# A mixture-of-experts layer with the two experts of a tile on alternate partitions, its share broadcasts to match, and a new order of the strands

## What was changed

Partition p of a tile of the 16-expert layer now belongs to expert p mod 2 of the pair instead of expert p div 64. The broadcast that fills `cr` therefore reads the two rows in turn 64 times, with 64 as the outer dimension of its source, where it read one row 64 times and then the other, with 2 as the outer dimension. Its size and the destination stay. The columns of the gate and up weights and the rows of the down weights are permuted on the host to match. All five strings of `ORDER` are replaced by others; of these only the first line of the SyncE string is shown.

```diff
@@ -52,120 +52,120 @@
 
 ORDER = {
     "sp": (
-        "M1S17M1S47M1S27F4S4F3S1F1M1F1S14P1S1P2S1P1S3P1S2P1S11M1S13A1S6F6S4F2S2F1S7M1S3P1S2P5S2F4S2F2S2F3S4F1S1F3S1F3A1"
...
+        "M1S23M1S41M1S25F4S2F2S2F1S2F1S1F1M1S11P2S2P1S2P1S2P1S2P1S13M1S13A1S6F6S2F1S2F1S2F1S6M1S4P6F1S4F5S2F3S6F4S2F5S2"
...
@@ -1655,7 +1655,7 @@
                             m = load_of(j, i)
                             if m >= NC:
                                 eng.wait_ge(*share_free(m - NC))
-                            src = (shares[2 * i - 2:2 * i, :].unsqueeze(1).broadcast_to([2, 64, T]) if two
+                            src = (shares[2 * i - 2:2 * i, :].unsqueeze(0).broadcast_to([64, 2, T]) if two
                                    else shares[i - 1:i, :].broadcast_to([128, T]))
                             dma(cr[m % NC][:, :], src).then_inc(s_cr[m % NC], 16)
                             yield
@@ -1722,9 +1722,8 @@
         c[p + "al"], c[p + "dd"], c[p + "op"] = halves(i[q + "A_log"]), halves(i[q + "D"]), halves(i[q + "out_proj"].T)
     c["lng"], c["lnb"] = i["L1_attn_ln_g"][:, None], i["L1_attn_ln_b"][:, None]
     c["l2r"] = i["L2_ffn_Wr"]
-    c["l2g"] = i["L2_ffn_Wg"].transpose(1, 0, 2).reshape(128, 1024)
-    c["l2u"] = i["L2_ffn_Wu"].transpose(1, 0, 2).reshape(128, 1024)
-    c["l2d"] = i["L2_ffn_Wd"].reshape(8, 128, 128).transpose(1, 0, 2).reshape(128, 1024)
+    c["l2g"], c["l2u"] = (i[f"L2_ffn_W{n}"].reshape(8, 2, 128, 64).transpose(2, 0, 3, 1).reshape(128, 1024) for n in "gu")
+    c["l2d"] = i["L2_ffn_Wd"].reshape(8, 2, 64, 128).transpose(2, 1, 0, 3).reshape(128, 1024)
     c["sg"], c["su"], c["sd"] = i["L2_ffn_Sg"], i["L2_ffn_Su"], i["L2_ffn_Sd"]
     c["a2q"], c["a2k"], c["a2v"] = i["L2_attn_Wq"].T, i["L2_attn_Wkv"][0:128].T, i["L2_attn_Wkv"][128:256].T
     c["a2o"] = i["L2_attn_Wo"].T
```

More of the change, by code:

```diff
@@ L59 @@
-        "4F1S2F1S2F8S4A1S8P1S2P3S6F1S2F3S1P2F1M1F1S5F3S1F1S7F4S2F1A1F2S2F1S2F1S10P2M1P2S2F1S2F3P2F2S4F1S2F2S6F9S2A1S8P2"
-        "S2P2S6F4S1F1P1F1P1F11A1F2P4F8P2F10A1P2F6P2F4P2F18A1P6A1F20"
+        "M1S23M1S41M1S25F4S2F2S2F1S2F1S1F1M1S11P2S2P1S2P1S2P1S2P1S13M1S13A1S6F6S2F1S2F1S2F1S6M1S4P6F1S4F5S2F3S6F4S2F5S2"
+        "A1S6P1S2P1S2P2S2M1S8P2S6F6S2F1A1F2S14P1M1P3S2F1S1F3S1P2F2S4F2S2F1S4F9S4A1S4P2S2F4S2P2S8P2S1M1S1F1S2F1S2F1S1F2S"
+        "1F2S6F6S2A1F2S2F1S10P2M1P2S2F1S2F4P2S4F2S2F2S4F4S2F5S2A1S8P2S2P2S4F1S2F3S2P1S1P1M1F1S3F1S2F2S1F1S1F2S4F7A1S2F1"
@@ L61 @@
+        "S2F1S8M1S2P4S4F4S2P2F2S2F2S2F1S4F8S2F1S2A1S4P1S2P1F4S2P2S2F1S2F1S6P1S2P1S1M1F1S3F1S2F1S1F1S5A1F1S2F4S2F2S2F1S2"
+        "F1S6P2S2P2S2F1P1F3P1F1S2F1S1F2M1S3F1S2F4S2F5S2A1S6P3S1P1S3F2S2F2S6P2S5M1F1S3F3S2F1S1F1S7F4S2A1F2S2F1S2F1S2F1S8"
+        "P2S1P2F1S2F4M1F1P2F1S5F1S1F1S7F4S2F5S2A1S4P1S2P1F4S2P2S2F2S5P2F11A1F2P4F9P2F9A1P2F8P2F2P2F17A1F1P6A1F20"
     ),
     "pe": (
-        "L23M1L1M1L1M1L1M1L2M1L1M1L1M2L1M1L3M3L1M2L5M1L6M1L1M1L1M2L3M1L1M1L1M2L1M1L3M3F1M1F1M1F21L1F3M1F2M1F3M1F6M1L1M1"
@@ L64 @@
[L64 to L92, removed]
+        "L23M1L1M1L1M1L1M1L2M1L1M1L1M2L1M3L1M1L3M2L5M1L6M1L1M1L1M1L1M1L2M3L2M2L1M1L1M2L2F1M1F1M1F24L1F2M1F1M1F2M1F6L2M1"
@@ new lines @@
+        "L1M1L5A1L1A2L3A2L1A1L1M1A2L2A1M1L1M1A1L1M1A1M1A2M1A1M2A4M1A2M1A3M1A1L1A1L1M1A1L1A1M1A1L1A1L1F1A1M1F1A1L1A1M1F2"
+        "A1F1L1F1L2F1A1F1A2L1A1F2A7F1A4F2A2F1A2F2A2F1A2F2A2F1A2F2A3F1A3F2A6F1A2F2A2F1A4F2A2F1A2F2A2F2A4F1A2L1A2L1A2M1A1"
+        "L1M1L1A1L1F1M1F1L1F2L1F1L1F2A1L1A1L1F1A1F2A1L1F1A1L1F2A1M1A3F1A1L1F2A1L1F1A1F2A1F1A1L1F2A1L1F1A1F2A1F1A1F4A1M1"
+        "F1A1F1A2F1A1M1F1A1M2F1A2F1A5F1A1F7A1L1M1L1A1M1A4L1A3L1A3L1A2L1A2L1A10L1A4L1A2M1A8M1A4M1A6L1A2L1A4M1A2L1A2M1A2L"
+        "1A3L1M1A4M1A1M1A1L1A1F1A1L1F1A1M1A1F2A1M1L1A1L1F1A1F1A1F1A1F1A1L1A1F1A1F1A4F1A1F2A2F1A1F1A1F1A1F1A1F2A1F1A2F2A"
@@ new lines @@
+        "1F1A1F5A1F1A2F2A4F1A4F2A2F2A4F1A2L1A2F1L1A2F1A10L1A1L1A1L1A2F2M1A10F1A2L1A2F1A2F1A2F1A2L1A2F1A2F1A1F1A2F2M1A2M"
+        "1A1L1F1A1L1F2A1L1A1F1A1F2A1F1A1L1F2A1L1F1A1F2A2F1A1F2A1F2A1L1A1F1A1F1A1L1F1A1L1M1A2F1A1F1A1L1A1F1A3F1A1F1A1F1A"
+        "1F2A1F1M1A1F2L1F1L1F1M1A1L1M1L1M1F1A1L1A2L1A6L1A12F1A2L1A2F1M1A6M1A2L1A31M3F1A1F1A3F1M1A1F1A1F1M1F1A1F1A1M1F1A"
+        "1L1A1L1A1L1M1A1L1M1A1L1A2F1A1M1F1A1L1A1M1A1F2A1F1A1L1F1A1F1A1L1F1A1L1A1F2A2F1A1F2A1F1A1F2A1L1F1A1F2A1F1A1F6A3F"
+        "2A1F1A3F2A2F1A2F2A3F2A5F1A4L1A2F1L1A2F1A6M1L1A2L1A2L1A2F2A4L1A2M1A2L1F1A2F1A2F1A2F1A2M1A2F1A2F1A2L1A3L1A2L1F1A"
@@ new lines @@
+        "1F2A1F1A1L1F2A1L1F1A1F2A1L1F1A1F3A1L1F2A1L1F1A1L1F2A1F2A2F1A1F1A1F1A4F1A1F1A1M1A1F1A3M1A1F1A1F2A1F2A2F1A1F2M1A"
+        "1L1F1M1L1F1M1A1L1A4L1A4L1A4L1A2L1A2F1A14M1A2M1L1A1L1A9F1A4F1A16L1M1A1L1M2F2A1L1A2F1A1F1M1A1F1M1F2A3M1F1A1L1M1A"
+        "1L1A1M1A3F1A1M1F1A1L1A1M1F2A2F1A1F1A1L1F1A1F1A1L2A2F2A1F1A1F2A1F1L1A1F2A1F1A1F2A1F1A1F2A1F3A1F1A2F2A4F1A2F2A2F"
+        "1A3F2A1F2A8F1A2L1A2F1L1A2F1A4L1M1L1A2F1L1A2F1M1A10L1A2M1F1A2F1A2F1A2F1A2F1A2F1A2L1A1F1A2F2A1L1F1A1L1F2A1L1F1A1"
+        "F2A1F1A1L1F2A1L1F1A1F2A1L1F1A1F2A1L1F2A1L1F1A1F1A1F1A1L1A1F1A2F1A1F1A5F1A1F1A1F1A1F2A1F1A1F1A1F1A1L1A1F1M1A1L1"
@@ new lines @@
+        "F1A1M1L1A1F1L1A4L1A2L1A2M1A2L1A6F1A8F1L1A6L1A2M1A4M1A2F1A2M1A4M1A2F1A2L1A2L1A6L1A11M2F1A1F1M1F1A1F3A1L2A3M1A2M"
+        "1A1L1A1M1A1L1A2M1L1A1L1M1A4F1A1M1F1A1M1A1F2A2F1A1F1A1L1F1A1F1A2F2A1F1A1F5A1F1A2F1A2F2A2F2A2F1A2F2A2F1A2F2A4F1A"
+        "2F2A4F1A2F2A2F2A4F1L1F1A1L1A1F1A2L1A2L1F1A1L1A3F1A10L1F1A2F1A2F1A2L1A2F1A2F2A1F2A1F2A1L1F2A1L1F1A1L1F2A1M1F1A1"
+        "L1M1F2A1L1F1A1F2A1L1F1A1M1F2A1L1F2A2F1A1L1F1A1F1A1L1A1F1A1F1A1F1A4F1A1F1A1F2A1F1A1F1A1F1A1F1A2L1A1F1A1L1F1A1L1"
+        "M1L1F1A1M1L1A4L1A6L1A6M1A8F1A6F1A2M1A6M1A10M1A2M1A15M1A1M1F1A1M1F1A1F2A2F2M1F1A1F1A1M1A4M1A1M1A1M1A3F1A1M1F1A1"
@@ new lines @@
+        "M1A2F2A3F1A1F1A1F1A1F1A2F2A1F1A1F2A1F3A1F4A3F2A2F1A2F2A2F1A2F2A3F1A3F2A2F1A2F2A2F2A4F1A2L1A2F1L1A2F1L1A2L1A2F2"
+        "L1A4F1A4F1A2F1A2F1A2F1A2F1A2F1A2F1A2M1A2F1A1F1A2F2M1A1M1A1F1A1F2A1F1A1F2A1F1A1F2A1F1A1F2A1F2A3F1A1F1A1M1F1A1M1"
+        "A2F1A1F1A1F1A4F1A1F1A1F1A1F2A1F1A1F1A1F1A1L1A1F1A1L1F1M1A1L1F1M1L1A1L1A4L1A4L1A2F1A10F1A16F1A2F1A25F2M1F1A2M1F"
+        "2M1F1A1M1A3F1A1F1A2F2A2F1A1F1A1F1A1F1A3F1A1F1A4F1A1F2A1F1A2F2A1F1A1F1A1F1A1F1A2F2A1F1A1F5A1F1A2F2A2F1A2F2A2F2A"
+        "2F1A2L1A2F1L1A2F1A2L1A2L1A2L1A2F2A8F3A2F1A2F1A2F1A2F1A2F1A2F1A2F1A2F1A2F1A2F1A2F1A2F1A2F1A2F1A2F1A1F3A1F1A1F1A"
@@ L93 @@
+        "1F1A1F1A1F1A1F1A1F1A1F1A3F1A5F1A1F1A7F1A1F1A1F1A1F1A1F1A1F1A1F1A1F1A1L1A1F1L1F1A1L1F1L1A1L1A2L1A2L1A2F1A10F1A8"
+        "F1A4F1A2F1A2F4A14F1A18F1A1F1A2F2A1F1A1F2A1F1A1F2A1F1A1F2A1F1A1F2A1F1A1F2A1F1A1F2A1F1A1F2A1F1A1F2A1F2A2F1A1F1A1"
+        "F1A3F1A1F1A1F1A3F2A1F5A3F1A2L1A2L1A2L1A2L1A2L1A2L1A2L1A49F1A1F1A31F1A1F1A6F1A2F1A2F1A2F1A2F1A2F1A2F1A2F1A2F1A4"
+        "2F13"
     ),
     "dve": (
-        "L16M1L1M10L1M6L1S2M1S1M2S4M1S3M1S3M3L1S1M1S3M1S4M2S3M1S4M1S3L1S3L1S4L1S1L1S18M2S2M1S4M1S20L1S5L1S6L1S1L1S1L2S2"
@@ L96 @@
[L96 to L115, removed]
@@ L116 @@
-        "1A4F1A2S1A6M1A2L1S1A2S1A3M3A3L1S2A2F1A2F1A2F2A2F1A2L1F1A2L1A2L1S1A3F1A2F5A3F1A2L1S1F1A2F1A3F1S1A1F1S1F1S1F1S2F"
-        "1S1F1S1F1S2F1S1F1S1F1S2F1S1F1S2F1S1F1S2F1S2M6S2L1M1F1M1A1F4S1L1M1L2F1L1F1S3F1S1M1F1S2F1S1F1S3F1S3F1S1F1S1F1S2A"
-        "1S1A1M1A2S1F1A2L1F1A2S1M1S1F1A2M1F1A2S1M1S1F1A2L1F1A2F1A2F1S1A4F1A2S1A2L1A2S1F1A2L1F1A1F1A1F1A3F1A3L2S1M1A2L1A"
-        "2S1L1A2S1A4S1A4M1A2S1A2F1A2S1A2M1A2S1A2S1A2S1A1L1S1A1M1S3F1S7F1S1L1S1L2S1L2S2L1S2F2S3M1S2A1S2F1S2M1S3M1S1M2S1M"
-        "2S1M2S2M1S1M1S3A1S1M2S2M1A1M1S1A13M2S2F1A2M1A2S1M1A5S2A6M1A6S1A3M3A3S1A2S2A1F1A2F1A1F2A2S1F1A2S1F1A4S1A2F1A2F5"
@@ L121 @@
-        "A2F1A2S1M1F1A2F1A1S1F1S1F1A1S1F1S1F1S2F1S1F1S2F1S1F1S2F2S2F1M1F1S2F1S1F1S1M3F1S2M3S1M1S3L1M1A1F1S2L1F1L2F1L1F2"
-        "S1F1S1M1S4F1M1S2F2S1M1S1F1S1F1S2A1F1S1A1S1F1A2S1M1S1F1A2F1A2S1F1A2F1A2S1F1A2S1F1A2S1M1F1S1M1F1A2S1F1A2S1F1A4S1"
-        "A2F1A2S1A2S1A2M1F1A2S1F3A1F1A3S2A6S1A2M1A10S1A4S1A2S1A5F1S1A1S4L1S5F1S3F1S1L5S1L1S2F1S4F1A1S3F1S16M1S1A1S1M1A5"
-        "M1F1A5M3A7F1A2F1A1F2A3F1A2F1A6F1A3F1A2F2A3F2A2F1A5F1A3F1A3F1A2F1A3F1A3F1A3F1A3F1A1F9L1F1L1F1L3F5A1F10A1F1A1F1A"
-        "2F1A2F1A3F1A3F1A4F1A10F1A2F1A2F1A2F1A3F1A29F1A4L1F5L6A1F1A6F1A2F5A2F1A2F1A2F1A2F1A2F1A2F2A2F1A2F1A2F2A2F1A2F1A"
@@ L126 @@
-        "2F2A2F1A2F1A4F1A8F1A2F4A18F1L7A68F1A1F5A3F6"
+        "L16M1L1M10L1M6L1S2M1S1M2S4M1S3M1S4M1S3M1S4M1S3M1S4M1S3L1M1S4M2S2M1S1L1S4L1S3L1S1L1S11M2S2M1S4M1S17L1S6L1S5L1S2"
+        "L1S1L1S1L1S2L1S2L1S5M1S1L1S1M1S2M9S4L1M6S1L1M1S2M1S4L1M1S5M3S2L1S3M3F1S1F3S2F1S1M1S1F1S2M2S1F1S1F5S2F1S3F1S2F1"
+        "S1F1S1M1F1S2F1S1L1F1S1F1S2F1S1M1F1S1L1M1F1M1L1F1S1F1S1M1F1S1F1S3M1F1S2F1M1S1M1S1F1S4M2S1L1S1M1S4M1S1L1S1L2S1L1"
+        "S7L1S4A2S1A1S2L1S1A1S3A2S1A2S1L1S1A1L2S1A5L1S2L1S1A1S1L1S2A3S3M1S1A3M1S2M7S1A2M2S1A3S3M1S2M2A1M1S1A2S1A5M2S2A3"
@@ new lines @@
+        "M1S1A3M1A2S1A2S1A2S1L1A2S1M1A2S1A2L1A4S1M3A2S1L1A2S1A2F1A2F1A1F2A1L1F1S2F1S1L3S2F1L1S1F5S3F1S2F1S1F1S1M1F1S1F1"
+        "S2F1M1F1S2F1S1F1S1M3A1S2M1F1S1F1S1F1S2F1S1M1F1S1F1S2F1M1F1S2F1S2M2S2L1A1S1M1S1A1S1L1S1L2S1L1F1S2F5M1L1M1F1S1M1"
+        "S1A2S1F1A2L1S1F1A2S1F1A2S1M2F1A2S1A6F1A2L1F1A2S1L1F1A2F1A2L1F1A2L1S1F1A2L1S1F1A2F1A2L1F1A2S1F1A2S1M1F1S2F1S1A2"
```

(17 more changed lines are left out.)

87 lines of the change are left out of this document (46 added, 41 removed).

## What the kernel has to compute

```python
def _L2_ffn_ref(x, Wr, Wg, Wu, Wd, Sg, Su, Sd):
    E, K, F = (16, 2, 64)
    shared = jax.nn.silu(xf @ Sg) * (xf @ Su) @ Sd
    probs = jax.nn.softmax(xf @ Wr, axis=-1)
    topk_p, topk_i = jax.lax.top_k(probs, K)
    cw = jnp.zeros((T, n_exp), x.dtype).at[jnp.arange(T)[:, None], topk_i].add(topk_p)

    def step(acc, ew):
        wg, wu, wd, c = ew
        y = jax.nn.silu(xf @ wg) * (xf @ wu) @ wd
        return (acc + y * c[:, None], None)
    routed, _ = jax.lax.scan(step, jnp.zeros_like(xf), (Wg, Wu, Wd, cw.T))
    return (routed + shared).reshape(b, s, d)

...
x = x + 0.5 * _L2_ffn_ref(_layernorm(x, axis=-1), L2_ffn_Wr, ...)
x = x + _L2_attn_ref(_layernorm(x, axis=-1), L2_attn_Wq, L2_attn_Wkv, L2_attn_Wo)
x = x + 0.5 * _L2_ffn_ref(_layernorm(x, axis=-1), L2_ffn_Wr, ...)
```

## Where the time went without the edit

| what | before |
|---|---|
| time, median of 3 runs | 3597.24 us (3592.97 to 3602.08) |
| the profiled execution | 3590.76 us, span 3589.0 us |
| busy PE / DVE / ACT / POOL | 2713.3 / 2618.9 / 1682.7 / 1696.2 us |
| share of the span | 76% / 73% / 47% / 47% |
| chain that ended last, by engine | PE 39%; DVE 28%; issue 11%; ACT 9%; DMA 6%; POOL 5%; SPq 3% |
| of it, waits for the share broadcasts | DMA cr<-shares 4% |

### One profiled run, no edit

One profiled execution on the slowest core, in us unless ns is written; L12 is line 12 of the kernel. 1 busy time (PEld: TensorE's weight loads), 2 busy tenths in 40 slices (PEclk: granted clock), 3 DMA queues, 4 the chain that ended last, 5 costly groups with the idle time before them and its releaser, 6 DMA issues.

```text
span 3589.0 us, 31663 instructions
## 1 busy us (share of the span) xinstructions
PE 2713.3 (76%) x8594; PEld 871.9 (24%) x8594; DVE 2618.9 (73%) x3818; ACT 1682.7 (47%) x2908; POOL 1696.2 (47%) x1349
## 2 busy tenths in 40 slices
...
DMA packets 158881, 253.22 MB, mean 71 GB/s; under 512 B 18928, under 2 KB 56688, under 8 KB 158448
## 3 DMA queue, kind: packets, MB, share of 16 engines
...
...
## 4 chain that ended last, share of the span: by engine, by line
PE 39%; DVE 28%; issue 11%; ACT 9%; DMA 6%; POOL 5%; SPq 3%; DVEq 0%; POOLq 0%; ACTq 0%
PE ps L466 39%; DVE rh L1194 6%; DVE nmx L1115 5%; DMA cr<-shares 4%; DVE xib L1173 3%; ACT ps L1487 2%; DVE xif L1173 2%; SPq L1642 2%; DMA Qs<-cTN 2%; ACT tN L1434 2%; POOL rb L1543 1%; POOL tF L1557 1%; DVE rh L1200 1%; DVE hA L867 1%; ACT L1231 1%
## 5 line engine op out<-in xcount | busy, mean ns | idle before, releaser
L1194 DVE TENSOR_TENSOR_SCAN rh<-ps,rb 128x512 f32<-128x512 f32 x512 | 622.9, 1217 | 105.8 <-ACT ps L1487 102.5
L1115 DVE TENSOR_REDUCE nmx<-ps 128x1 f32<-128x512 f32 (+3 forms) x1024 | 550.2, 583 | 147.9 <-PE ps L466 146.5
L1434 ACT ACTIVATE tN<-ps 128x512 f32<-128x512 f32 (+3 forms) x1024 | 473.8, 515 | 238.2 <-PE ps L466 234.8
L1532 POOL TENSOR_TENSOR rh<-rh,cs 128x512 f32<-128x512 f32 x256 | 391.1, 1532 | 378.4 <-DVE rh L1194 377.8
L466 PE MATMUL ps<-tN,strip 128*64 128x512 f32 (+3 forms) x2048 | 507.6, 574 | 10.1 <-DVE hN L1133 7.2
L466 PE MATMUL ps<-hF,W 128*128 128x512 f32 x592 | 395.4, 755 | 96.3 <-DVE tF L1055 44.4
L1543 POOL TENSOR_TENSOR rb<-duf,bs 128x512 f32<-128x512 f32 x256 | 386.4, 1527 | 115.9 <-DVE rh L1194 110.7
L466 PE MATMUL ps<-tF,W 128*128 128x512 f32 x544 | 353.5, 745 | 89.2 <-POOL tF L1557 71.1
L1543 POOL TENSOR_TENSOR rb<-dub,bs 128x512 f32<-128x512 f32 x256 | 379.1, 1500 | 76.2 <-DVE rh L1194 65.7
L1557 POOL TENSOR_TENSOR tF<-tF,cr 128x512 f32<-128x512 f32 x128 | 172.6, 1348 | 486.7 <-DMA cr<-shares 436.2
L466 PE MATMUL ps<-Ks,Qs 48*128 48x512 bf16 (+3 forms) x1024 | 291.2, 435 | 76.0 <-DVE nmx L1115 69.6
...
## 6 DMA issues: line engine op xcount, KB each, us to landing
cr<-shares SPq DMA_DIRECT2D x256, 256.0 KB
bs<-rowsf SPq DMA_DIRECT2D x128, 256.0 KB, 3.6
cs<-rowsf SPq DMA_DIRECT2D x128, 256.0 KB, 3.3
bs<-rowsb SPq DMA_DIRECT2D x128, 256.0 KB, 3.7
cs<-rowsb SPq DMA_DIRECT2D x128, 256.0 KB, 3.3
...
```

The costliest lines, as they stand in the source:

```text
L1115: red(nmx[:, qt, 8 * a + i:8 * a + i + 1], PA[u % 3][:, 0:nk], AX.X, ALU.max, negate=True).then_inc(s_red, 1)
L1194: eng.tensor_tensor_scan(rh[n % NH][:, g, :], PS, rb[n % NBB][:, g, :], 0.0, ALU.mult, ALU.add).then_inc(s_h, 1)
L1434: act(tN[e % NP][:, q0:T], PA[a][:, 0:T - q0], ACT.Exp).then_inc(s_ex, 1)
L1532: tt(h, h, cs[n % NB][:, :], ALU.mult).then_inc(s_cp, 1)
```

## Forecast, written ahead of the run

The prediction took DVE and PE to be busy for most of the middle and to take over the chain as waits go. Sum: 3597 - 30 (tail) - 50 (middle) - 10 (SyncE's queue) = 3507 us, 8 times in 10 between 3420 and 3575.

## Measured

Faster: a run takes 3.6% less time than it did.

| | before | after |
|---|---|---|
| time, median of 4 runs | 3595.64 us (3592.97 to 3602.08) | 3468.27 us (3455.6 to 3473.44) |
| ratio to before | | 0.9638, 95% interval 0.9606 to 0.967 |
| the profiled execution, its span | 3590.76, 3589.0 us | 3473.44, 3471.7 us |
| busy PE / DVE / ACT / POOL | 2713.3 / 2618.9 / 1682.7 / 1696.2 us | 2673.0 / 2635.7 / 1701.2 / 1692.3 us |
| start of the last scan instruction (L1194) | 2931.1 us | 2849.3 us |

The change made the kernel 127 us faster.

What follows compares the result with a forecast made beforehand.

Steps and rivals of the forecast that it cites:

- the form with 2 outside is slow: Share broadcasts of the 16-expert layer: 2 as outer dimension is slow, 64 expected to behave like 128.
- the row of three issues with 11.27 us: SyncE's queue, 16-expert layer: three issues take 4.19 and 11.27 us, against 1.87 and 2.76 us with 128 outside.
- the single issue of 5.11 us: SyncE's queue, 16-expert layer: the next issue behind the first three share broadcasts takes 5.11 us.
- some 331 us of GpSimd's waiting for the shares: Before the 16-expert layer's multiply: 436.2 us of waits fall to the 8-expert layer's 105.0, about 331 us removed.
- only a part of the wait lies on the path: Whole span: most of GpSimd's removed waiting is off the path; the chain has only 144 us of share broadcasts.
- The tail, forecast at 30 us: Tail: the chain shows 11.9% of 330 = 39 us for share broadcasts, of which 30 us count as gained.
- The middle, forecast at 50 us for the waits and 10 us for SyncE's queue: Middle: of the other 105 us half, 50, counts since DVE and PE take over; SyncE's queue gives 10 more.
- the chain's 4% for the share broadcasts: Whole span: DMA cr<-shares holds 4% of the chain, 0.04 x 3589 = 144 us, part of it the 8-expert layer's.
- "Work on the engines is unchanged": All engines: the change leaves their work the same, and the weight permutation costs nothing on the chip.
- The new orders, put at zero: The replaced engine orders: neither gain nor cost, 0 us.
- The way to the other side that the prediction named: New orders fit real durations worse; engines' queues hold each other back by over 90 us: 3620 us; chance of slower 0.06.

Runs made afterwards that it cites:

- the quick kernel: The changed kernel with all of ORDER as in the kernel before, so the new transfer under the old orders: 3445.53 us against 3591.3 us, ratio 0.9597.

## Review

### Why the prediction was right, and which of its terms was too small

The cause. The gain comes from the outer dimension of the source in the share broadcasts of the 16-expert layer. With the new transfer and the old orders the kernel took 3445.53 us against 3591.3 us (ratio 0.9597, 0.9568 to 0.9626); with the old transfer and the new orders it took 3591.3 us, no change (ratio 1.0014, 0.9995 to 1.0033). With the old layout and each broadcast cut into two of one row on 64 partitions it took 3446.77 us: the experts need not alternate, it is enough that 64 stands outside.

That the form with 2 outside is slow and the one with 64 outside behaves like 128: right. The prediction read this from GpSimd's waits and from SyncE's issues in the 16-expert and the 8-expert layers. One of its readings was not what it seemed: the row of three issues with 11.27 us holds two waits for a free buffer, while the single issue of 5.11 us is real. Before, the DMA engines moved 49 GB/s at a tenth of their capacity and a multiply followed every 5.35 us in the tail; after, the broadcasts of both layers land after 3.3 us in the median, and VectorE sets a pace of 4.51 us. The packet count rose by 1792, 14 for each of 128 transfers, as it does if each ends on 16 engines instead of two; 128 unread transfers of the old form brought 128 x (128 + 2) packets, and 128 of the new form 128 x (128 + 16).

That some 331 us of GpSimd's waiting for the shares would go: 277 went in the 16-expert layer, 436.2 to 159.0 us. GpSimd was not idle that much less, because its waits for VectorE's product rose from 50.5 to 182.8 us in the same place: the idle time before the multiply fell by 145 us. That only a part of the wait lies on the path was right, since 117 us of the span went.

The tail, forecast at 30 us: right in size, and partly by luck. It is 35 us shorter from the last scan's start to the end, and 26 us shorter with the new transfer under the old orders. But the chain lost there not only waits for the share broadcasts (46 us before, 16 after). DMA, POOL and SPq together went from 104 to 44 us of the tail, and PE and DVE took 31 of these 60 back, 476 to 507 us. The prediction counted neither, and the two nearly cancel.

The middle, forecast at 50 us for the waits and 10 us for SyncE's queue: too small. It gained 82 us, and with the old orders 121 us. The step that failed was to take the chain's 4% for the share broadcasts as nearly all that the slow transfers cost there, and then to halve it. The chain of before also had POOL at 5% and SPq at 3%, and within DMA's 6% the attention's transfers (Qs<-cTN) at 2%; these shrank with the same change:

```profile
PE 43%; DVE 35%; ACT 9%; issue 9%; POOL 2%; DMA 1%; DVEq 0%; SPq 0%; POOLq 0%; ACTq 0%
```

This is the chain with the new transfer under the old orders. Added up from the pieces of the chain, without the rounding of the shares, DMA, POOL and SPq went from 465 us of the span before to 111 us, or 354 us less, of which the waits for the share broadcasts are 129 (140 to 11 us). "issue" lost 92 us more. PE and DVE went from 2395 to 2682 us and so took back 287. The two busy engines did take over most of what left the chain, as the prediction argued, but the sum it started from, 144 us, was less than half of what left. A part of the rest is the backlog behind slow transfers. Before, a load of `cs` took up to 17.5 us to land, and an issue of it up to 7.8 us; after, 5.9 and 0.7 us. These rows are the loads of `cs`, before and after:

```profile
L1610 SPq DMA_DIRECT2D cs<-rowsf x128: 314/320/6557, 118.1 to 2746.5; - x128
L1610 SPq DMA_DIRECT2D cs<-rowsb x128: 319/320/7826, 220.9 to 2918.6; - x128
DMA to landing us min/median/max: 3.0/3.3/17.5
...
L1610 SPq DMA_DIRECT2D cs<-rowsf x128: 319/320/680, 117.0 to 2671.5; - x128
L1610 SPq DMA_DIRECT2D cs<-rowsb x128: 319/320/597, 216.0 to 2837.2; - x128
DMA to landing us min/median/max: 3.0/3.3/5.9
```

By themselves 128 slow broadcasts that nothing reads, added to the quick kernel before every second load of `cs`, cost 22 us more than 128 quick ones (3480.05 against 3457.84 us). In the kernel before they came in runs of three, so that the backlog there may well have cost more; no run shows it. The exact split between it and GpSimd's own waits, which hold back the scan's work behind them in the same queue, stays open. The time that SyncE spends on issuing is not the cost by itself: its single issues add up to 894 us before and 654 us with the new transfer under the old orders, but to 827 us with the broadcasts cut into halves, which was as quick (3446.77 against 3445.53 us).

"Work on the engines is unchanged": this term was put at nothing, and it was not quite nothing. With the same 8594 matmuls TensorE was busy 2713.3 us at a granted clock of 0.781 before, 2673.0 us at 0.797 after, and 2637.0 us at 0.803 with the new transfer under the old orders. Of the 40.3 us between the first two, 21.8 lie in the middle and 18.5 in the tail. What of this reached the time was not measured by itself. It is small beside the gain: 13 executions of the kernel before on one chip had clocks from 0.781 to 0.794 and times from 3582.54 to 3601.83 us, so that, as an estimate from these, a difference of the clock of this order is worth under 20 us. Against it stand 12 more loads of ScalarE's activation tables, 145 before and 157 after, of 1.28 us each, which came with the new orders.

The new orders, put at zero: near, perhaps a little too kind. With the quick transfer, on one chip, the changed kernel took 3456.81 us (ratio 0.9613, 0.959 to 0.9635) and the same with the old orders 3449.47 us (0.9595, 0.958 to 0.961). They brought no gain; a cost of some microseconds is likely and not settled. The way to the other side that the prediction named, orders that lose more than the transfer gives, did not come about.

The total, 3507 us forecast against 3468.27 us measured, was thus right in direction and in its main cause, and some 39 us too high. Between the two profiled executions 22 of them lie in the middle and 5 in the tail; the rest is that the medians are 127 us apart and these two executions 117.
